# First self-attention of a perceiver block: convolution taps stored apart, half of the Fourier columns, masked values made ahead of the loop, row sums by a column of ones

## What was changed

Four edits, all in this stage.

1. *Taps apart.* ACT's copies of keys and values (`projected`) write the four taps to four contiguous blocks of 256 tokens. They read PSUM with a step of 4 elements and write in order; `compress` then reads 256 elements in a row.
2. *256 Fourier columns.* The input is real, so the transform of column 256 - j has the same cosine part and the opposite sine part as that of column j. `wf` keeps 129 cosine and 127 sine columns. Along tokens there is one product for the even and one for the odd part, and DVE adds them to `x` in four instructions (two of them on columns in falling order) where there was one.
3. *Masked values ahead.* All eight `vbd` are made in front of the loop, in banks 2 and 3, between the last projections. The wait of `weigh(n)` on `vbd` is gone; it waits for `norm(n-1)` instead, since it now writes columns 0 to 271 of bank 0 each time.
4. *Row sums by a column of ones.* `vbd` has a 17th column for each head, which makes the sum come out of `weigh`; DVE's sum (L1713) is gone and the reciprocal reads the product.

The table of constants is 512 columns narrower. In PE's and ACT's programs the convolution of the values now comes before the projections of the queries.

```diff
@@ PE: fold_output, compress, values, weigh, along_channels, along_tokens
-                        ins = mm(bank[5 + i][:, :], woT[:, o, i * P:i * P + P],
-                                 const[:, C_CS + o * 2 * D:C_CS + (o + 1) * 2 * D], start=(o == 0), stop=(o == KC - 1))
+                        ins = mm(bank[5 + i][:, 0:D], woT[:, o, i * P:i * P + P],
+                                 const[:, C_CS + o * D:C_CS + o * D + D], start=(o == 0), stop=(o == KC - 1))
...
-                                 (kT, vT)[kind][:, c, f:TOK:CF], start=(f == 0), stop=(f == CF - 1))
+                                 (kT, vT)[kind][:, c, f * (TOK // CF):(f + 1) * (TOK // CF)], start=(f == 0), stop=(f == CF - 1))
...
-                    after(pe, q["vbd"], n)
-                    after(pe, q["normed"], n - 1)
+                    after(pe, q["vbd"], n - 1)
...
                     pe.wait_ge(q["ptc"], n + 1)
-                    pe.wait_ge(q["vbd"], min(n + 2, NT))
+                    after(pe, q["normed"], n)
+                    flat = vbd[n].rearrange("p h d -> p (h d)")
...
-                        ins = mm(bank[0][:, D + at:D + end], scT[n % 2][0:KG, a, :], vbd[n % 2][0:KG, at:end],
+                        ins = mm(bank[0][:, at:end], scT[n % 2][0:KG, a, :], flat[0:KG, at:end],
...
-                    for c in range(2):
-                        ins = mm(bank[3][:, 0:D], const[:, C_BD + c * P:C_BD + c * P + P], aft[n % 2][:, c * D:c * D + D],
-                                 start=(c == 0), stop=(c == 1))
-                    ins.then_inc(q["yw"], 1)
+                    mm(bank[3][:, 0:HALF], const[:, C_BD:C_BD + P], aft[n % 2][:, 0:HALF], start=True, stop=True)
+                    mm(bank[3][:, D:D + HALF - 2], const[:, C_BD + P:C_BD + 2 * P], aft[n % 2][:, HALF:D],
+                       start=True, stop=True).then_inc(q["yw"], 1)
@@ ACT: projected
-                    A((qT, kT, vT)[m // 2][:, m % 2, h * 512:h * 512 + 512], bank[4 + i % 2][:, :], copy).then_inc(q["prc"], 1)
+                    to, of = (qT, kT, vT)[m // 2][:, m % 2, h * 512:h * 512 + 512], bank[4 + i % 2][:, :]
+                    if m >= 2:
+                        to = (kT, vT)[m // 2 - 1][:, m % 2, :].rearrange("p (f t) -> p f t", f=CF)[:, :, h * P:h * P + P]
+                        of = of.rearrange("p (t f) -> p f t", f=CF)
+                    A(to, of, copy).then_inc(q["prc"], 1)
@@ DVE: values, sums, norm, added and the loop
-                def sums(n):
-
-                    dve.wait_ge(q["exp"], n + 1)
-                    mine(V.tensor_reduce(ssum[:, :], heads(n), AX_X, ALU.add))
-                    mine(V.reciprocal(srcp[:, :], ssum[:, :]))
-
                 def norm(n):
...
+                    o = bank[0][:, 0:NH * HW].rearrange("p (h d) -> p h d", d=HW)
+                    mine(V.reciprocal(srcp[:, :], o[:, :, HD]))
...
-                    finish(V.tensor_tensor(x[:, n, :], x[:, n, :], bank[3][:, 0:D], ALU.add), q["yc"], n)
+                    even, odd = bank[3][:, 0:HALF], bank[3][:, D:D + HALF - 2]
+                    low, high = x[:, n, 1:HALF - 1], x[:, n, D - 1:HALF - 1:-1]
+                    V.tensor_tensor(x[:, n, 0:HALF], x[:, n, 0:HALF], even, ALU.add)
+                    mine(V.tensor_tensor(high, high, even[:, 1:HALF - 1], ALU.add))
+                    V.tensor_tensor(low, low, odd, ALU.add)
+                    finish(V.tensor_tensor(high, high, odd, ALU.subtract), q["yc"], n)
...
                 dve.wait_ge(blanked, 1)
+                for n in range(6):
+                    values(n)
                 scores(0)
-                values(0)
+                values(6)
+                values(7)
                 for n in range(NT):
-                    if n >= 2:
-                        added(n - 2)
-                    sums(n)
                     if n + 1 < NT:
                         scores(n + 1)
-                        values(n + 1)
+                    if n:
+                        added(n - 1)
                     norm(n)
-                added(NT - 2)
                 added(NT - 1)
```

More of the change, by code:

```diff
@@ L62 @@
 KQ = QB * NKEY
+HW = HD + 1
+HALF = D // 2 + 1
 V_BQ, V_BK, V_BV, V_CB, V_BO, V_NK, V_NV = 0, 2, 4, 6, 8, 10, 12
@@ L82, in shape_constants @@
     turn = (np.outer(d, d) % D) * (2 * np.pi / D)
[L83 to L84 removed]
+    cs = np.concatenate([np.cos(turn)[:, 0:HALF], np.sin(turn)[:, 1:HALF - 1]], 1).reshape(KC, P, D)
+    c[:, C_CS:C_CS + KC * D] = cs.transpose(1, 0, 2).reshape(P, -1)
     turn = (np.outer(p % T, p % T) % T) * (2 * np.pi / T)
@@ L329, in perceiver_block @@
         woT = ar.take(KC, D)
-        wf = ar.take(KC, 2 * D)
+        wf = ar.take(KC, D)
         kbd = [ar.take(KC, 8, KQ) for _ in range(2)]
@@ L333, in perceiver_block @@
         scT = [ar.take(2 * HG, P) for _ in range(2)]
-        vbd = [ar.take(D) for _ in range(2)]
+        vbd = [ar.take(NH, HW) for _ in range(NT)]
         av = [ar.take(NH, HD) for _ in range(2)]
         avT = [ar.take(KC, P) for _ in range(2)]
-        aft = [ar.take(2 * D) for _ in range(2)]
+        aft = [ar.take(D) for _ in range(2)]
         KG = HG * KQ
@@ L893, in along_channels @@
                     for c in range(KC):
-                        ins = mm(bank[2][:, :], avT[n % 2][:, c, :], wf[:, c, :], start=(c == 0), stop=(c == KC - 1))
+                        ins = mm(bank[2][:, 0:D], avT[n % 2][:, c, :], wf[:, c, :], start=(c == 0), stop=(c == KC - 1))
                     ins.then_inc(q["aw"], 1)
@@ L914, in self_short @@
                     compress(0, c)
-                for i in range(8, 12):
-                    project(i)
                 pe.wait_ge(q["prc"], 8)
@@ L919, in self_short @@
                     compress(1, c)
-                pe.wait_ge(q["prc"], 12)
-                scores(0)
+                project(8)
+                project(9)
                 pe.wait_ge(q["cvc"], 4)
@@ L924, in self_short @@
                 values(0)
+                values(1)
+                project(10)
+                values(2)
+                values(3)
+                project(11)
+                values(4)
+                values(5)
+                pe.wait_ge(q["prc"], 12)
+                scores(0)
+                values(6)
+                values(7)
+                pe.wait_ge(q["vbd"], NT)
                 for n in range(NT):
@@ L1271, in fold_output @@
                     act.wait_ge(q["wfw"], i + 1)
-                    A(wf[:, i, :], bank[5 + i][:, :], copy).then_inc(q["wfc"], 1)
+                    A(wf[:, i, :], bank[5 + i][:, 0:D], copy).then_inc(q["wfc"], 1)
             def self_short():
@@ L1318, in channels @@
                     after(act, q["yw"], n - 1)
-                    A(aft[n % 2], bank[2][:, :], copy).then_inc(q["ac"], 1)
+                    A(aft[n % 2], bank[2][:, 0:D], copy).then_inc(q["ac"], 1)
                 for i in range(8):
                     projected(i)
-                for c in range(KC):
-                    compressed(0, c)
+                for kind in range(2):
+                    for c in range(KC):
+                        compressed(kind, c)
                 for i in range(8, 12):
                     projected(i)
-                for c in range(KC):
-                    compressed(1, c)
                 exps(0)
@@ L1692, in values @@
                     dve.wait_ge(q["vrw"], n + 1)
-                    after(dve, q["pvw"], n - 1)
-                    V.tensor_tensor(vbd[n % 2][0:KG, :], bank[0][0:KG, 0:D], const[0:KG, C_HEAD:C_HEAD + D], ALU.mult)\
+                    V.tensor_tensor(vbd[n][0:KG, :, 0:HD], bank[2 + n % 2][0:KG, 0:D].rearrange("p (h d) -> p h d", d=HD),
+                                    const[0:KG, C_HEAD:C_HEAD + D].rearrange("p (h d) -> p h d", d=HD), ALU.mult)\
                      .then_inc(q["vbd"], 1)
@@ L1732, in self_short @@
                 dve.wait_ge(ln_norm, 2 * NT)
-                V.scalar_tensor_tensor(x[:, :, :], bank[7][:, 0:D].unsqueeze(1).to_broadcast([P, NT, D]),
-                                       const[:, C_FIRST:C_FIRST + 1], x[:, :, :], ALU.mult, ALU.add).then_inc(q["bias"], 1)
+                for to, of in ((x[:, :, 0:HALF], bank[7][:, 0:HALF]), (x[:, :, D - 1:HALF - 1:-1], bank[7][:, 1:HALF - 1])):
+                    ins = V.scalar_tensor_tensor(to, of.unsqueeze(1).to_broadcast([P, NT, of.shape[1]]),
+                                                 const[:, C_FIRST:C_FIRST + 1], to, ALU.mult, ALU.add)
+                ins.then_inc(q["bias"], 1)
                 dve.wait_ge(q["bias"], 1)
@@ L1741, in self_short @@
                                   .to_broadcast([P, first.shape[1], 1])).then_inc(q["null"], 1)
+                for n in range(NT):
+                    ins = V.tensor_copy(vbd[n][0:KG, :, HD:HW], const[0:KG, C_HEAD:C_HEAD + D:HD].unsqueeze(2))
+                mine(ins)
                 dve.wait_ge(blanked, 1)
+                for n in range(6):
+                    values(n)
                 scores(0)
-                values(0)
```

(9 more changed lines are left out.)

15 lines of the change are left out of this document (6 added, 9 removed).

## The computation

```python
def _L0_attn_ref(x, Wqkv, conv_w, conv_b, null_k, null_v, W_out, b_out):   # 16 heads of 16, CF = 4
    q, k, v = jnp.split(x @ Wqkv, 3, axis=-1)
    k = _compress(k, conv_w, conv_b)      # convolution in groups, 4 taps, stride 4: 32 tokens -> 8 keys
    v = _compress(v, conv_w, conv_b)
    k = jnp.concatenate([null_k, k], axis=1)      # 9 keys for each sequence
    v = jnp.concatenate([null_v, v], axis=1)
    dots = jnp.einsum('bhid,bhjd->bhij', q, k) * d ** (-0.5)     # then a causal mask on blocks of 4
    attn = jax.nn.softmax(dots, axis=-1)
    out = jnp.einsum('bhij,bhjd->bhid', attn, v)
    out = out.transpose(0, 2, 1, 3).reshape(b, t, d) @ W_out + b_out
    return jnp.fft.fft(jnp.fft.fft(out, axis=-1), axis=-2).real
...
x = x + _L0_attn_ref(_layernorm(x, axis=-1), ...)
```

## Where the time went without the edit

| | us |
|---|---|
| median of 3 runs | 1110.85 (1109.88 to 1112.46) |
| span of the profiled execution | 1111.7 |
| fold of the output weights to the last statistics of the stage | 234.5 to 355.4 |
| its lead-in on PE (products, convolution, first scores) | 248.9 to 287.0 |
| its loop over 8 tiles | 287.0 to 355.4 |

### Its profile

The page is one execution under the profiler, slowest core; times in us unless marked ns, Lnnn a source line. Parts: engine busy times, 40 slices in busy tenths (PEclk is TensorE's granted clock), DMA queues, the critical chain, the costliest instruction groups (busy, mean ns, idle before and its releaser), DMA issues. The chain is left out here.

```text
span 1111.7 us, 24268 instructions
## 1 busy us (share of the span) xinstructions
PE 940.4 (85%) x8690; PEld 760.3 (68%) x8690; DVE 537.2 (48%) x1598; ACT 466.6 (42%) x1374; POOL 339.7 (31%) x388
## 2 busy tenths in 40 slices
PE   5899999979787779999986599999986866799990
PEld 3677777744465569999975377777764655699980
DVE  3565656540364511111118698777775665222222
ACT  2677677732233123333324466777764640111100
POOL 2311112000110231111131668888871423211120
PEclk9899999979899589999997899999999776899995
DMA  8211119000000289888832101111000004798953
GB/s 249 74 40 40 40 38 263 2 1 1 0 1 1 87 312 342 324 325 323 304 136 73 39 2 40 40 40 38 0 2 2 2 1 166 283 325 304 314 197 123
DMA packets 48979, 136.03 MB, mean 122 GB/s; under 512 B 15800, under 2 KB 35520, under 8 KB 42880
## 3 DMA queue, kind: packets, MB, share of 16 engines
q1 hardware_dynamic: 45152, 124.67, 32.3%
q0 software_dynamic: 3744, 10.26, 2.4%
HBM read 117.54 MB, written 17.38 MB: 121 GB/s over the span
## 5 line engine op out<-in xcount | busy, mean ns | idle before, releaser
L1058 PE MATMUL lower<-arena 128*128 128x128 f32 x1472 | 176.6, 279 | 18.6 <-ACT arena L1397 6.8
L1058 PEld LDWEIGHTS lower<-arena 128*128 128x128 f32 x1472 | 174.1, 195 | 24.5 <-issue 12.7
L1069 PE MATMUL upper<-arena 128*128 128x256 f32 x552 | 126.6, 379 | 0.0
L2115 POOL DMA_INDIRECT ytok<-arena,dest x46 | 44.1, 959 | 266.7 <-DMA ytok<-arena,dest 129.8
L653 PE MATMUL upper<-wkv,arena 128*128 128x256 f32 x512 | 121.4, 379 | 0.0
L1069 PEld LDWEIGHTS upper<-arena 128*128 128x128 f32 x552 | 101.7, 191 | 12.0
L653 PEld LDWEIGHTS upper<-wkv,arena 128*128 128x128 f32 x512 | 94.0, 190 | 11.2
L1397 ACT ACTIVATE arena<-lower,arena 128x128 f32<-128x128 f32 x184 | 52.5, 369 | 107.7 <-PE lower L1058 107.7
L1906 DVE COPY arena<-upper 128x256 f32<-128x256 f32 x46 | 19.5, 424 | 140.1 <-PE upper L1069 73.1
L689 PE MATMUL upper<-const,arena 128*128 128x128 f32 x512 | 80.4, 280 | 6.4 <-ACT arena L1202 6.2
L624 PE MATMUL upper<-wkv,arena 128*128 128x256 f32 x256 | 72.0, 416 | 10.7 <-ACT arena L1139 6.8
(11 more groups left out here) (247 smaller groups left out, 1755.2 us busy)
## 6 DMA issues: line engine op xcount, KB each, us to landing
arena<-in_ew_dram SPq DMA_DIRECT2D x23, 2048.0 KB
arena<-in_ew_dram SPq DMA_DIRECT2D x23, 1536.0 KB
arena<-in_ctxT_dram SPq DMA_DIRECT2D x16, 1028.0 KB, 5.1
xslot<-zero SPq DMA_DIRECT2D x2, 2967.0 KB, 19.0
arena<-xslot SPq DMA_DIRECT2D x46, 129.0 KB, 4.2
arena<-ytok SPq DMA_DIRECT2D x8, 512.0 KB, 5.9
const<-in_const_dram SPq DMA_DIRECT2D x1, 1156.0 KB, 7.7
x<-in_x_dram SPq DMA_DIRECT2D x1, 1024.0 KB, 5.8
```

The lines of the kernel that those rows point to most:

```text
L1058: ins = mm(bank[1 + half][:, i * P:i * P + P], ew[k][:, at:at + P], exT[k % 2][:, c, :], start=(c == 0), stop=(c == KC - 1))
L1069: ins = mm(bank[4 + k % 2][:, 0:D], eh[k % 2][:, i, :], ew[k][:, at:at + D], start=(i == 0), stop=(i == nh - 1))
L2115: G.indirect_dma_start(out=ytok[l], out_offset=bass.IndirectOffsetOnAxis(ap=dest[k][:, 0:1], axis=0), in_=eys[k % 2], in_offset=None).then ...
```

## A guess before measuring

Pace was set by PE's wait in the fold, strided convolution reads and a PE-DVE loop cycle of 7.20 us. Gains 7.8 + 6.1 = 13.9, say 14.0, took span 1111.7 to 1097.7, median 1096.8; range 1092 to 1104.5.

## Measured

Change in run time: -1.1%.

| | before | changed |
|---|---|---|
| median of 5 runs, us | 1109.88 (1108.19 to 1112.46) | 1098.88 (1092.57 to 1104.16) |
| ratio to before | | 0.9888 [0.9855, 0.9922] |
| span of the profiled execution | 1111.7 | 1090.7 |
| a steady iteration of the loop | 7.20 | 6.23 |

The change saves 11.0 us. The profiled execution is the fastest of the five: its own time is 1092.57, 1.87 above its span. Ratios leave out executions in the slow state, which here are two of the twelve of the second experiment (1121.21 and 1124.01).

What follows compares the result with a forecast made beforehand.

Steps and rivals of the forecast that it cites:

- fold: Products with `wf` before the layer-norm square root: halved columns and a shorter last copy gain 1.9 us (bounds 0.9, 3.6).
- convolution: Lead-in, 32 MATMULs of keys and values: reading taps in order, 0.216 instead of 0.45 us each, gains 7.5 us.
- first scores land sooner: End of lead-in: 1.9 plus 7.5 less 1.6 for values ahead, so first scores land 7.8 us sooner.
- scores(0) to scores(2): Loop's first two tiles: 15.7 us before, 10.3 to 13.9 expected, 13.1 taken with most of the low clock staying.
- steady period: Steady loop: new cycle from norm to norm sums to 6.57, say 6.6 us, against 7.2; gain 3.0 us.
- tail: Loop's end, from landing of scores(7) to the last statistics: 16.2 us, a gain of 0.5.
- D: Rival, 0.05: the convolution gets no faster, or ACT's stepped PSUM copies take over 1.7 us; time 1104.
- E: Rival, 0.10: clock rises a stretch sooner behind fold (1.7), first two tiles run at high clock (2.8); 1092.3.
- C: Rival, 0.08: DVE's additions on falling columns are slow; two of four at 0.62 give 1102, all four 1107.
- A: Rival, 0.18: PE's clock falls more often in the loop; three stretches cost 5.1 us, giving 1102.
- B: Rival, 0.04: the loop stays at 1.2 GHz, period 10.4 us; with all eight tiles 1127.
- offset: Last step of the sum: median of runs taken as 0.85 us below the profiled span, 1097.7 to 1096.8.

Runs made afterwards that it cites:

- second experiment: Kernel before with the 256 Fourier columns alone (fold, along-tokens, four additions), in the old order: median of twelve 1115.21, ratio 1.003.
- 1094.10: Profiled execution from the first repeat of the unaltered changed kernel, whose median was 1099.75, ratio 0.9898; this execution took 1094.10 us.
- 1100.82: Profiled execution, longest of its own runs, from a later repeat of the unaltered changed kernel (median 1099.88, ratio 0.99); it took 1100.82 us.
- filler products: Changed kernel plus unread 256-column products in PE's pauses, five ahead of the loop and two per iteration: 1095.32, ratio 0.9869.
- norm first and filler: Changed kernel with DVE's norm ahead of the additions, plus five unread products ahead of the loop alone: 1086.11, ratio 0.9788.
- third: Kernel before with masked values ahead and the column of ones in the new order, 512 Fourier columns and strided taps kept: 1113.47, ratio 1.0023.

## Looking back

### Why the prediction was right, point by point

The sum of the terms for the stage was 13.9; the profiled execution shows 17.5, and the median of the whole program 11.0. By terms, in the profiled execution:

| term | forecast | measured |
|---|---|---|
| fold | 1.9 | 1.9 |
| convolution | 7.5 | 14.76 - 7.24 = 7.5 |
| PE's wait before the first scores | 0.25 | 0.25 |
| first scores land sooner (less the 0.28 from ahead of the stage) | 7.8 | 9.4 |
| scores(0) to scores(2) | 13.1 | 277.26 to 288.49 = 11.2 |
| steady period | 6.6 | 6.23 |
| tail, from the last scores | 16.2 | 320.36 to 337.6 = 17.3 |
| loop | 62.3 | 60.4 |

*Fold and convolution* came as worked out. The experiments bear out the convolution from both sides, 7.7 added alone and about 7 when undone, and so reject **D**. Of the rule of the Trainium skill (SBUF — State Buffer, Door 1: The DMA port swizzle) that each new line costs a penalty, the trace agrees for PE's reads of SBUF (0.45 against 0.22 us a MATMUL); no run here shows a penalty for ACT's reads of PSUM, 597 ns with the step of four and 597 without. Of PSUM the section says only that patterns that are not contiguous slow down matmuls; to put ACT's reads under the same rule was the prediction's own step.

*First scores.* The 1.6 us beyond the forecast come from the clock, which is at 1.00 from 245.72, where the first projections start at 246.71. That is the upper bound that the fold's term named and the first half of **E**.

*Loop, first two tiles.* I put the price of the low clock at the top of its range. Only 286.65 to 290.07 is low, so 11.2, inside 10.3 to 13.9.

*Steady loop.* The cycle from norm to norm is what the rows show. From the end of a norm (306.43) through turn-back, scores, along-channels, `weigh` and along-tokens to the first addition (310.58) it is 4.15 us, against 4.16 in the sum. The 0.34 too much is in what DVE does alone: additions 1.04, not 1.24; statistics 0.34 until the next starts, not 0.46; reciprocal 0.27, norm 0.43. A DVE instruction that the program doesn't make wait starts before the one ahead has ended (311.96 against 311.62 + 0.43), and I had added whole durations. Where the program has a wait between two, as between the second and the third addition, there is no overlap (311.10 against 310.78 + 0.28). That the wait is on a cycle and not on the amount of work is shown by the norm-first order: the same instructions, 1 us less per tile. The fall of the additions' price, **C**, is out: 0.28 each.

*Tail.* 1.1 us longer than forecast, since the clock is at 0.50 in it (331.02 to 334.43).

*From the profile to the median.* This step held only in part. I let **A** (the clock falls more often) and **E** (it rises sooner) stand as rivals and took the middle. Both occur: E's first half in the executions of 1092.57 and 1094.10, A in the loops of 1094.10 and 1100.82. Over the 17 runs of the changed kernel the time follows the mean granted clock with a correlation of -0.95, about 8 us for each 0.01; in 55 runs of the kernel before it is -0.6 and about 5 us. The mean clock is 0.9152 against 0.9210, and the standard deviation of the times 4.0 against 2.5. From these slopes I estimate that 3 to 5 us of what a shorter loop wins are given back to a lower clock, in the stage or elsewhere. That is an estimate from a correlation; no run holds the clock and changes only the loop. The mechanism of the prediction was right; the term that was mis-sized is the allowance for the clock. The stage alone gave 17.5 in the profiled execution, 3.6 more than the sum of 13.9, and the median of the whole program gave 11.0, 6.5 less than that. The two errors are of opposite sign, and that the total came out within 2.1 is in part luck. **B** did not occur.

*The offset.* I took the median as 0.85 below the span of the profiled execution. The runs of before last 1.8 to 1.9 longer than their span, so that execution took about 1113.5, 2.7 above the median of its three runs, and the profiled execution of the changed kernel lies 6.3 below the median of its five. In the forecast the offset cancels: it amounts to 14.0 off the median of three. Of the 21.0 between the two profiled executions some 9 are these two distances, which is nearly all that parts 21.0 from 11.0; the last us is the median of before, 1110.85 of three runs and 1109.88 of five.

### What to carry to other kernels

When a wait in a loop over two engines is taken away, write down the new cycle before pricing anything: here it ran from norm to norm through an addition that no later tile was waiting for, and moving that addition behind the norm (three lines) was worth some 15 us more, 26 in all against the kernel before. Parts of one cycle must be measured together: two parts of this change were each slower alone (+3.3, +2.6) and were worth some 9 us beyond their sum in company. And the profiled execution is one draw: 17 runs of the changed kernel lie over 15 us, 55 of the kernel before over 13. Take the period from the profile and the time from the runs.

### What the runs showed of the hardware that was not expected

- ACT reads PSUM with a step of 4 float32 elements at no cost (597 ns for 512 elements either way), and DVE writes and reads SBUF columns in falling order at none (0.28 us for 127 columns against 0.29 for 129 in rising order), while PE's moving operand with the same step costs twice as much (7.38 against 3.62 us for 16 MATMULs of 256 columns).
- Sixteen transposes, with PE idle 3.00 us before them, ran from 242.62 to 245.92 in the first profile of the changed kernel, at a clock of 0.55 in 242.31 to 245.72, and it was 1.00 from 245.72, before any projection. In the profile of the 1100.82 execution the same transposes, behind the same pause, ran from 241.97 to 245.65, and the clock was still 0.50 in the stretch behind them, with the projections running from 246.43:

```profile
244.67:248.09 3.42, 2.64 (x7) 1.41 (x6) 2.93 (x14) 1.19 (x2) 0.00 (x0) 0.50 0.00 0
```

  The Trainium skill (TensorE: Matmul & The Clock Gate, Part 4: PE-mode transpose) says that transposes do not count as PE being busy in the same way. The first trace has the clock rise behind transposes alone, the second has it stay low, so the two together neither confirm nor refute it.
- The spread of a kernel's runs differs, and no rule for it comes out. Standard deviations in us: 4.0 for the changed kernel (pauses of 0.81 and 0.50 in 6.23), 2.7 with the same loop and strided taps, 2.5 with filler products, 2.2 with norm first, 4.2 with norm first and filler, 5.4 with a pause of 2.33 (second experiment), 2.4 with one of 0.94 (third). The range of 17 runs of the changed kernel (1089.29 to 1104.16) is wider than the effect of the change. Which pause makes the clock fall in one execution and not in the next stays open.
